# A two-layer graph network kernel: the filtered rows' store moved to the head of the sync engine's step, Newton steps two groups behind, a contiguous eviction, tables loaded between stores

## The diff under test

It has these parts. (1) In the first edge stage SP issues the store of batch s-5 first, then the edge load, then the spread; the spread moves to even steps, one step nearer to its use, and waits for the same first-layer batch. (2) In the first stage the Newton refinement, the shift and the normalisation follow the statistics one group later, and input rows have 8 buffers instead of 4. (3) The transposes write PSUM in edge order, so that DVE evicts to `acc` contiguously. (4) ACT makes the first bells before its last normalisations. (5) In the middle the four tables are loaded behind stores 0, 6, 12 and 18 of `h1` instead of all ahead of them, and the MLP's hidden rows have their own buffers (`hidden`) in place of `fo`, so that ACT drops its wait for the last filtered stores.

```diff
-        x_in = cut_up(work, 0, 4)
+        x_in = cut_up(work, 0, 8)
+        hidden = cut_up(work, 0, 2)
...
         @block.sync
-            for s in range(NG + 3):
+            for s in range(NG + 7):
...
-                    wait(sp, a_norm, s - 3)
-                    sp.dma_start(x_in[s % 4], x_rows[s]).then_inc(xa_in[s % 4], 16)
-                if live(s, 3, NG):
-                    j, k = s - 3, (s - 3) % 2
+                    wait(sp, a_norm, s - 7)
+                    sp.dma_start(x_in[s % 8], x_rows[s]).then_inc(xa_in[s % 8], 16)
+                if live(s, 7, NG):
+                    j, k = s - 7, (s - 7) % 2
...
             def edges_0(s, u):
+                if live(s, 5, NB):
+                    b, k = s - 5, (u - 5) % 2
+                    wait(sp, filtered, b + 1)
+                    sp.dma_start(filt_dram[bass.ds(b, 1)]..., fo[k]).then_inc(filt_out[k], 16)
                 if live(s, 0, NB):
                     ...
                     sp.dma_start(eb[r], edge[bass.ds(s, 1)]...).then_inc(e_in[r], 16)
-                if u % 2 == 1 and live(s, -7, NB):
-                    wait(sp, z1_done, s + 1)
-                    spread(s + 7, u // 2)
-                if live(s, 5, NB):
-                    b, k = s - 5, (u - 5) % 2
-                    wait(sp, filtered, b + 1)
-                    sp.dma_start(filt_dram[bass.ds(b, 1)]..., fo[k]).then_inc(filt_out[k], 16)
-            for r in range(4):
+                if u % 2 == 0 and live(s, -6, NB):
+                    wait(sp, z1_done, s)
+                    spread(s + 6, (u // 2 + 3) % 4)
+            for r in range(3):
                 spread(2 * r, r)
...
-            for tile, dram in tables:
-                sp.dma_start(tile, dram).then_inc(tables_in, 16)
+            table_turns = [NG * i // len(tables) for i in range(len(tables))]
             for j in range(NG):
                 sp.wait_ge(b_norm, j + 1)
                 sp.dma_start(h1_dram[...], mb[j % 2][:]).then_inc(h1_out[j % 2], 16)
+                if j in table_turns:
+                    tile, dram = tables[table_turns.index(j)]
+                    sp.dma_start(tile, dram).then_inc(tables_in, 16)
...
         @block.scalar
-            for s in range(NG + PRE + 2):
-                if live(s, 2, NG + PRE):
-                    j, k = s - 2, s % 2
+            for s in range(NG + PRE + 3):
+                if s == NG + 8:
+                    first_bells()
+                if live(s, 3, NG + PRE):
+                    j, k = s - 3, (s - 3) % 2
...
-            for k in range(2):
-                act.wait_ge(filt_out[k], 16 * NB // 2)
...
         @block.tensor
-                turn(bank[s % 4], lambda t: mb[k][:, t * P:(t + 1) * P]).then_inc(a_turned, 1)
+                for t in range(T):
+                    last = nc.tensor.transpose(in_edge_order(bank[s % 4][:])[:, t, :], mb[k][:, t * P:(t + 1) * P], ident[:])
+                last.then_inc(a_turned, 1)
...
         @block.vector
-                    V.tensor_scalar(acc[:, j * B + 1:(j + 1) * B + 1].rearrange("f (p t) -> f t p", t=T),
-                                    rows(bank[j % 4]), one_eps[:], None, ALU.mult).then_inc(a_acc, 1)
+                    V.tensor_scalar(acc[:, j * B + 1:(j + 1) * B + 1], bank[j % 4][:], one_eps[:], None, ALU.mult).then_inc(a_acc, 1)
...
-                moments(s, NG + PRE, s % 4, group_of(s) ..., a_mv, s - 1, (s - 1) % 4, a_newton, a_shift)
+                moments(s, NG + PRE, s % 4, group_of(s) ..., a_mv, s - 2, (s - 2) % 4, a_newton, a_shift)
```

More of the change, by code:

```diff
@@ L164, in program @@
         tables_in = sem("tables_in")
-        xa_in, xb_in = sems("xa_in", 4), sems("xb_in", CHUNKS)
+        xa_in, xb_in = sems("xa_in", 8), sems("xb_in", CHUNKS)
         a_mv, a_rstd, a_shift, a_norm, a_turned, a_acc, a_log, a_newton = (sem("a_" + n) for n in (
@@ L231, in group_of @@
         def group_of(j):
-            return x_in[j % 4] if j < NG else held[:, (j - NG) * B:(j - NG + 1) * B]
+            return x_in[j % 8] if j < NG else held[:, (j - NG) * B:(j - NG + 1) * B]
         def x1_of(g):
@@ L256, in edges_0 @@
             def edges_0(s, u):
+                if live(s, 5, NB):
+                    b, k = s - 5, (u - 5) % 2
+                    wait(sp, filtered, b + 1)
+                    sp.dma_start(filt_dram[bass.ds(b, 1)].rearrange("a p c -> (a p) c"), fo[k]).then_inc(filt_out[k], 16)
                 if live(s, 0, NB):
@@ L261, in edges_0 @@
                     sp.dma_start(eb[r], edge[bass.ds(s, 1)].rearrange("a p c -> (a p) c")).then_inc(e_in[r], 16)
-                if u % 2 == 1 and live(s, -7, NB):
-                    wait(sp, z1_done, s + 1)
-                    spread(s + 7, u // 2)
-                if live(s, 5, NB):
-                    b, k = s - 5, (u - 5) % 2
-                    wait(sp, filtered, b + 1)
-                    sp.dma_start(filt_dram[bass.ds(b, 1)].rearrange("a p c -> (a p) c"), fo[k]).then_inc(filt_out[k], 16)
-            for r in range(4):
+                if u % 2 == 0 and live(s, -6, NB):
+                    wait(sp, z1_done, s)
+                    spread(s + 6, (u // 2 + 3) % 4)
+            for r in range(3):
                 spread(2 * r, r)
@@ L368, in norm, with square, bell, first_bells @@
                 return last
-            for s in range(NG + PRE + 2):
-                if live(s, 2, NG + PRE):
-                    j, k = s - 2, s % 2
+            def square(b, r):
+                wait(act, spread_in[r], fills(b, 2 * r, 8, 16))
+                nc.scalar.activation(basis[r], basis[r], ACT.Square, bias=neg_mu[:]).then_inc(squared, 2)
+            def bell(b, r):
+                wait(act, squared, b + 2)
+                nc.scalar.activation(basis[r], basis[r], ACT.Exp, scale=-GAMMA).then_inc(based, 2)
+            def first_bells():
+                act.wait_ge(bias_ready, 1)
+                square(0, 0)
+                bell(0, 0)
+                square(2, 1)
+            for s in range(NG + PRE + 3):
[3 more added lines that the diff above has]
+                    j, k = s - 3, (s - 3) % 2
                     wait(act, a_shift, j + 1)
@@ L381, in _ @@
                     near_rstd(s % 4, a_log, a_rstd, s)
[L383 to L389, removed]
             def edges_0(s, u):
@@ L420, in edges_0 @@
                     nc.scalar.activation(mb[k][:], mb[k][:], ACT.Relu).then_inc(relu0, 1)
-            act.wait_ge(bias_ready, 1)
             for k in range(2):
                 act.wait_ge(h0_out[k], landed(NG, k, 2))
-            square(0, 0)
-            bell(0, 0)
-            square(2, 1)
             pipeline(act, NB, 4, edges_0, 8)
             act.wait_ge(win0, NB)
-            for k in range(2):
-                act.wait_ge(filt_out[k], 16 * NB // 2)
             for s in range(NG + 4):
@@ L436, in _ @@
                     wait(act, b_mlp, s - 1)
-                    nc.scalar.activation(fo[s % 2], bank[s % 2][:], ACT.Relu, bias=c01[:]).then_inc(b_relu, 1)
+                    nc.scalar.activation(hidden[s % 2], bank[s % 2][:], ACT.Relu, bias=c01[:]).then_inc(b_relu, 1)
                 if live(s, 4, NG):
@@ L557, in _ @@
                     wait(pe, b_x1, j - 1)
-                    nc.tensor.matmul(bank[2 + k][:], w02[:], fo[k], start=True, stop=True).then_inc(b_mlp, 1)
+                    nc.tensor.matmul(bank[2 + k][:], w02[:], hidden[k], start=True, stop=True).then_inc(b_mlp, 1)
                 if live(s, 2, NG):
@@ L679, in mark_good @@
                 V.scalar_tensor_tensor(code[:], base_i[0:1, :], 1.0, good[0:1, :], ALU.add, ALU.mult).then_inc(codes_ready, 1)
-            for s in range(NG + PRE + 4):
-                if live(s, 4, NG):
-                    j = s - 4
+            for s in range(NG + PRE + 5):
+                if live(s, 5, NG):
+                    j = s - 5
                     wait(dve, a_turned, j + 1)
-                    V.tensor_scalar(acc[:, j * B + 1:(j + 1) * B + 1].rearrange("f (p t) -> f t p", t=T),
-                                    rows(bank[j % 4]), one_eps[:], None, ALU.mult).then_inc(a_acc, 1)
-                if s == NG + 4:
+                    V.tensor_scalar(acc[:, j * B + 1:(j + 1) * B + 1], bank[j % 4][:], one_eps[:], None, ALU.mult).then_inc(a_acc, 1)
+                if s == NG + 5:
                     find_bad()
@@ L691, in _ @@
                 if live(s, 0, NG):
-                    wait(dve, xa_in[s % 4], fills(s, s % 4, 4, 16))
+                    wait(dve, xa_in[s % 8], fills(s, s % 8, 8, 16))
                 elif live(s, 0, NG + PRE):
@@ L695, in _ @@
                 if live(s, 0, NG + PRE):
[L696 to L699, removed]
+                    wait(dve, a_norm, s - 5)
+                if live(s, 2, NG + PRE):
+                    wait(dve, a_rstd, s - 1)
+                moments(s, NG + PRE, s % 4, group_of(s) if s < NG + PRE else None, a_mv, s - 2, (s - 2) % 4, a_newton, a_shift)
             def code_of(b):
```

## What the kernel has to compute

```python
h = maximum(layernorm(x), 0)
aggr = segment_sum(relu(h[src] + edge_attr), dst)            # layer 0
z = (1 + eps) * h + aggr
x = x + (relu(z @ W1 + b1) @ W2 + b2)
h = maximum(layernorm(x), 0)                                 # layer 1
bf = exp(-128 * (dist[:, None] - linspace(0, 1, 128)) ** 2)
bf = ssp(ssp(bf @ W1 + b1) @ W2 + b2)                        # ssp: softplus - log 2
msg = h[src] * edge_attr * bf * smooth_cutoff(dist)
x = x + ssp(segment_prod(msg, dst) @ W3 + b3)
```

## Baseline

| | |
|---|---|
| time, median of 3 (lowest, highest) | 4924.49 us (4913.82, 4927.99) |
| profiled execution: its own time, span | 4947.99 us, 4946.2 us |
| busy: PE, DVE, ACT, POOL | 74%, 70%, 60%, 65% |
| granted TensorE clock, mean | 0.873 of full speed |
| stores of `filtered_edges` issued | 416, from 156.0 to 2708.5 us |
| chain that ended last | POOL 32%, DMA 23%, PE 23%, issue 13%, DVE 5% |
| DMA of `filtered_edges<-work` in that chain | 22% of the span |

### Profiler output for the unedited kernel

How to read it: one execution, slowest core, us unless ns; L and a number is a source line. 1 busy time by engine, 2 the same in 40 slices (tenths; PEclk the granted TensorE clock), 3 DMA queues, 4 the chain that set the end, 5 groups by cost and what they waited for, 6 DMA issues and landing times.

```text
span 4946.2 us, 81431 instructions
## 1 busy us (share of the span) xinstructions
PE 3654.6 (74%) x18246; PEld 2485.0 (50%) x18246; DVE 3475.0 (70%) x6016; ACT 2958.3 (60%) x6313; POOL 3202.9 (65%) x3383
## 2 busy tenths in 40 slices
PE   2777777777777777777778677777777777777776
PEld 1344444444444444444444366666666666666664
DVE  7677777777777777777778766666666666666666
ACT  6666666555656666565656655555555555555555
POOL 7666666565666666665650477777777777777776
PEclk9899999999999999999999788888888888888888
DMA  6455555555555555555554333333333333333333
GB/s 199 153 176 171 170 165 168 161 169 169 170 170 170 167 163 172 164 171 164 170 165 149 140 106 105 104 106 106 105 104 106 106 104 105 105 105 104 105 106 101
DMA packets 334534, 694.83 MB, mean 140 GB/s; under 512 B 79472, under 2 KB 80496, under 8 KB 333808
## 3 DMA queue, kind: packets, MB, share of 16 engines
q1 hardware_dynamic: 225648, 472.55, 29.3%
q0 software_dynamic: 106640, 219.17, 17.0%
q10 hardware_dynamic: 2160, 2.31, 0.1%
HBM read 565.01 MB, written 128.71 MB: 140 GB/s over the span
## 4 chain that ended last, share of the span: by engine, by line
POOL 32%; DMA 23%; PE 23%; issue 13%; DVE 5%; SPq 2%; ACT 1%; DVEq 1%; POOLq 0%; ACTq 0%
POOL work L312 32%; DMA filtered_edges<-work 22%; PE bank L520 7%; PE bank L528 5%; PE bank L539 5%; PE bank L510 4%; DVE work L748 3%; PE bank L488 2%; SPq L254 2%; DVE stats L634 1%; DMA work<-in_x_rows 1%; ACT message L366 0%; DVE mean_var L649 0%; DVEq L702 0%; DMA h<-message 0%
## 5 line engine op out<-in xcount | busy, mean ns | idle before, releaser
L312 POOL DMA_INDIRECT held<-h,src_i x1592 | 1505.0, 945 | 967.5 <-DVE message L776 473.3
L312 POOL DMA_INDIRECT work<-h,src_i x1664 | 1579.6, 949 | 520.3 <-issue 506.9
L488 PE MATMUL bank<-ident,work 128*128 128x128 f32 x4992 | 906.6, 312 | 563.0 <-ACT message L468 562.9
L466 ACT ACTIVATE work<-work,cut_start 128x128 f32<-128x128 f32 x1664 | 648.4, 390 | 874.8 <-DMA work<-h,src_i 862.7
L488 PEld LDWEIGHTS bank<-ident,work 128*128 128x128 f32 x4992 | 675.0, 160 | 923.5 <-ACT message L468 463.8
L396 ACT ACTIVATE work<-work 128x1024 f32<-128x1024 f32 (+1 forms) x418 | 440.2, 1053 | 1010.6 <-DVE work L753 1010.6
L539 PE MATMUL bank<-work,w 128*128 128x512 f32 x832 | 476.9, 657 | 549.6 <-DVE work L748 549.6
L748 DVE SCALAR_TENSOR_TENSOR work<-bank,c12m,work 128x512 f32<-128x512 f32 x416 | 309.7, 745 | 698.0 <-DMA filtered_edges<-work 698.0
L861 DVE TENSOR_TENSOR bank<-bank,work 128x512 f32<-128x512 f32 x416 | 291.0, 700 | 582.3 <-PE bank L488 574.4
L520 PEld LDWEIGHTS bank<-work,message 128*128 128x128 f32 x3328 | 507.8, 228 | 330.6 <-issue 282.1
L468 ACT ACTIVATE message<-work,cut_rest 128x128 f32<-128x128 f32 x1664 | 641.9, 386 | 0.0
(11 more groups left out here) (95 smaller groups left out, 4336.7 us busy)
## 6 DMA issues: line engine op xcount, KB each, us to landing
work<-in_dist_rows SPq DMA_DIRECT2D x208, 512.0 KB, 5.1
work<-in_edge SPq DMA_DIRECT2D x416, 256.0 KB, 4.0
filtered_edges<-work SPq DMA_DIRECT2D x416, 256.0 KB, 4.5
work<-filtered_edges SPq DMA_DIRECT2D x416, 256.0 KB
work<-h,src_i POOLq DMA_INDIRECT x1664
held<-h,src_i POOLq DMA_INDIRECT x1592, 3.9
h<-message SPq DMA_DIRECT2D x50, 256.0 KB, 2.0
work<-in_x_rows SPq DMA_DIRECT2D x25, 256.0 KB, 3.8
```

Of the source, the lines that this page charges most:

```text
L312: pool.indirect_dma_start(out=tiles(b)[:, t * P:(t + 1) * P], out_offset=None, in_=table, in_offset=bass.IndirectOffsetOnAxis(ap=src_i[:, ...
L466: nc.scalar.activation(start_rows[k][:, t * P:(t + 1) * P], ga[u][:, t * P:(t + 1) * P], ACT.Copy, scale=cut_start[:, bass.ds(s * T + t, 1)])
L488: last = nc.tensor.transpose(out_bank[:, t * P:(t + 1) * P], tile_of(t), ident[:])
```

## Timing with the edit

The edit saved 11.9% of the run time.

The changed kernel takes 4333.64 us (median of 4, 4331.1 to 4338.76), against 4920.78 us (4913.82 to 4927.99) for the kernel before on the same chip: a ratio of 0.8808, 95% interval 0.8791 to 0.8825, or 587 us less.

What follows compares the result with a forecast made beforehand. After the store wait, DVE, PE and POOL's gathers were to bound the first edge stage, taken at 5.25 us a batch. 4924 - 365 (that stage) - 20 (middle and first stage) = 4540 us, between 4430 and 4690.

Steps and rivals of the forecast that it cites:

- What binds before: First edge stage: DVE's every second softplus waits for a late filtered-row store, 56.0 us idle in 200, 1.73 us a batch.
- What the reordering does: First edge stage: store leaves right after the product, lands in 4.5 us; loop of some 9 us for two batches stops binding.
- What binds next: First edge stage: DVE 4.44, PE 4.73, POOL's gathers 5.0 us a batch; taken as 5.25, saving 365 us over some 400 batches.
- the allowance for a slower TensorE: First edge stage: PE, idling less, may get clock 0.83 instead of 0.91 and then need 5.2 us a batch.
- The middle: Between the edge stages: most of the 13.63 us store that stood behind the tables goes, saving about 10 us.
- The first stage: Stage before the edge stages: hidden loads and the shorter eviction save about 10 us.
- The strongest way to the other side: First edge stage: spread lands late for ScalarE's square, PE clock drops; 6.25 us a batch, about 4940 us; slower given 0.02.

## Afterwards

### Why the gain was larger than predicted

The main cause of the 587 us is the place of one DMA in SP's step. SP first waited for PE's transposes and, in every second step, for PE's first layer; these stood in PE's order behind the second layer, which waited for DVE's softplus, and that waited for an earlier store. Every second store of filtered rows, the one that the softplus waited for, so left 3.3 us after its product on the mean and took 5.2 us to land; with the 3.9 us from softplus to product that ring took 12.4 us for two batches. With the store first it leaves 0.1 us after the product, and no softplus waits any more. With this edit alone the kernel before took 4346.6 us instead of 4958.3 us on the same chip, 612 us less.

- **What binds before (every second softplus waits for the store, 56.0 of 200 us): right.** The wait is 0.0 after. That part held.
- **What the reordering does (loop of some 9 us for two batches, no longer binding): right that it stops binding, its length too long.** In all 416 batches of the changed kernel the softplus waits 0.0 us. The estimate had 4.5 us of landing; with the store ahead of the edge load and the spread it lands in 2.8 us on the mean for the slower kind, so the loop would need some 7 us, and DVE's own work for two batches is 8.9. The delay ahead of the store had two parts, the first layer with the spread, and the transposes with the edge load. With only the spread moved, which removes the wait for the first layer, the kernel took 4566.9 us; so both counted.
- **What binds next (5.25 us a batch over 400 batches, 365 us): this is the step that failed.** The stage ran at 4.76 us a batch over 415, and saved 578 us. The 0.49 us a batch, some 200 us, are two errors of about the same size.
  - From 5.0 to 4.76 us, some 100 us: the gathers' 1.25 us, 5.0 us a batch, was read rightly, but it was set against the compute's batches as if both started together. POOL starts at 11 us, before there is anything to add, and is 23 batches ahead at the first addition. So the compute's 416 batches have to wait only for the last 393 of POOL's: 393 x 5.02 = 1973 us, where the stage measured 1974.5. Until about 900 us the compute ran on that lead at DVE's own 4.43 us. POOL's record runs from 11.3 us to its last gather at 2101.1 us: 2090/1664 = 1.256 us a gather, with hardly a stop. The trace of the kernel before has what this takes: a first gather at 11.6 us and 1664 of 1.25 us end at 2092 us.
  - From 5.25 to 5.0 us, some 100 us: the allowance for a slower TensorE went the wrong way. The clock rose, from 0.91 in the stage to 0.99 to 1.00, and PE's time a batch fell from 4.73 to 4.38 us (197.4 us for 45.1 batches). PE had idled 43.9 of 200 us for the softplus, 2.7 us at each of 16 waits; of the two levels, 1.2 and 2.4 GHz, it now has the higher one nearly throughout. The second edge stage's 0.83 was no guide, as PE waits there in nearly every batch (132 waits of 1.3 us in 670 us, about 134 batches). The Trainium skill, page "TensorE: Matmul & The Clock Gate", part "The HAM clock gate (the "warmup" mystery)", puts it as "the default state is throttled, and activity releases the throttle"; by that rule a PE that waits less is granted more, and the trace agrees.
- **The middle (10 us from the tables between the stores): right in size.** From the last store of the filtered rows to the first load of the second edge stage it is 91.3 us instead of 101.2; with only the store moved it is 101.1. The store of `h1` that stood 13.63 us in the chain stands 5.13 us now, while two later ones, of 3.62 and 3.42 us, have joined it. The tables' new places were not run apart from the hidden rows' own buffers.
- **The first stage (10 us): the stage gained more, the kernel nearly nothing.** The first store of filtered rows leaves 22 us earlier, 18 us of it by the parts of the first stage. But the edge stage ends with POOL's last gather, which starts at 2101.1 us with the new first stage and at 2100.9 us with the old one. With the first stage put back the kernel took 4337.3 us, on the second chip, within 4 us of the 4333.6 us that the whole change took on the first.
- **The strongest way to the other side (the spread lands late, the wait only moves, 4940 us): did not happen.** A wait did move, to the gathers, but only down to their pace.

That POOL's gathers are the limit once the lead is used up is shown, not only argued: with one of four left out from batch 26 on the kernel took 4201.5 us, some 130 us less, and DVE was busy 200.00 of 200 us.

What stays open: whether the three parts of the first stage are worth the 4 us that remain, which is within what the runs and the two chips differ by, and which of them made the stage itself shorter, as none was run by itself. Moving the store shortened both its delay and its landing, and no run parts the two. Nor was the rise of the clock parted from the shorter waits that came with it.

### What to carry to other kernels

In a queue that issues DMAs for several engines, put first in each step the transfer whose condition is met first and whose landing others wait for; a wait ahead of it joins loops that have nothing to do with each other, and transfers ahead of it can make it land later (here 5.2 us against 2.8). To forecast what binds next, follow the next limit as an engine of its own from its first instruction to its last, with the lead that its ring allows, instead of dividing a stage by its batches. And work taken off a stage that only lets the compute start earlier is worth next to nothing where the engine that sets the end is already running.

### What the hardware showed that was not expected

- The time from one gather to the next did not change with what else the DMA engines did: 945 ns and 0.30 us behind it, with 169 GB/s in the kernel before and with 208 to 231 GB/s after.
- TensorE's granted clock went with how its idle time lay. With waits of 2.7 us at every second batch it was 0.91; with the spread alone moved, PE idled 22.2 of 200 us for the softplus, 1.2 us at every second batch, and it was 0.99; with 1.3 us in nearly every batch, in the second edge stage, it was 0.83.
- A store of 256 KB from SP's queue landed 4.5 us after its issue (median, 2.0 to 6.0) when it stood behind the edge load or the spread, and 2.2 us (2.0 to 4.8) at the head of the step, in the kernel with one gather of four left out.
- The eviction of 128x512 from PSUM to `acc` took 1118 ns with a strided write and 747 ns with a contiguous one, while the four transposes of a group, which write PSUM in strides now, take 1.13 us in the chain, as they did before.
